# Cross attention of a decoder layer: probabilities times values for two steps in one run, and where two tiles of weights are cast

## The chip, the cores and the metric

The kernel runs on the eight cores of one Trainium2 chip. Each core takes 4 of the 32 batches and does the whole layer for them; the cores do not exchange data. The metric is the device time of the slowest core, in microseconds (us). A core has five engines that each run their own instructions in order and meet only at semaphores: TensorE (PE in the profile; its weight loads are PEld), VectorE (DVE), ScalarE (ACT), GpSimd (POOL) and SyncE (SP), which here starts transfers.

## The reference, cut to what matters

A post-norm decoder layer over 32 sequences of 100 tokens, width 512, in float32: self attention, cross attention over 1444 context tokens, gated feed-forward. The change is in the second and third of them.

```python
def cross(x, ctx):                         # 32 query heads of 16, 8 key heads, 4 query heads share one
    q = heads(rmsnorm(x, ln_w) @ wq.T); k = heads(ctx @ wk.T); v = heads(ctx @ wv.T)
    attn = softmax(einsum('bhqd,bhkd->bhqk', q, k) / sqrt(16), axis=-1)
    return merge(einsum('bhqk,bhkd->bhqd', attn, v)) @ wo.T

def ffn(x):                                # weights are int32 in -128..127, each row with a scale
    h = silu(x @ gate.T * gs) * (x @ up.T * us)       # 512 -> 1792
    return h @ down.T * ds

x = layernorm(x + self_attention(x))
x = layernorm(x + cross(x, ctx))
x = layernorm(x + ffn(x))
```

## The kernel before, in words

Three functions follow one another: `encode` (self attention, and keys, values and queries of the cross attention), `attend` (the cross attention and its norm) and `feed_forward`.

**attend** works on 8 parts, one for each batch and half of its key heads. A part is cut into 12 steps (k = 0 to 11) of 120 or 121 keys, 96 steps in all. In step s of part h:

- `scores(s, 0)` and `scores(s, 1)` (L1311): two matmuls for each of two pairs of key heads, 120 keys x 400 (4 query heads x 100 tokens) each, into `c_ps_st`, which has one place for each pair. Before it writes a place, TensorE waits until the exponentials of the step before have been read from it (`exp_done`).
- ScalarE takes the exponential of each pair (L1408) into `c_prob`. `c_prob` has two slots, by s modulo 2; before step s writes, `values(s - 2)` must be done (`pv_done`).
- `values(s - 1)` (L1326, matmuls on L1334): probabilities times values of the step before, four matmuls in the program, one for each key head. Their weights are 17 columns wide, and their outputs start at partitions 0, 32, 64 and 96 of `c_ps_pv`, so the four run side by side. Being float32, each stands in the trace as two, so a step shows eight.
- Between them stand matmuls of a later part's scores, whose maxima must be known before that part's exponentials: `take_maximum` (L1289, matmul on L120, the last of a pair three matmuls on L125). VectorE reduces each (L1438). They run through three banks of `c_ps_mx`, used in turn by all other small work too: the use i waits until use i - 3 was read (`mx_read`). There are 38 maxima for a part, three in most steps and four in steps 1 and 7. Part 0 must also make up those of part 1, six or seven to a step until step 6. From part 6, step 7 on there are none left.
- Other work has fixed steps: in step 1 the output of the part before is turned (L1343) after ScalarE copied it (L1400), in step 7 the maxima are turned (L1308), and in every second part the projection follows (turn in step 2, twelve matmuls in step 4, norm in 6, turn in 7).

TensorE's order within a step is written in the loop that starts at L1378: scores of pair 0, up to two maxima, scores of pair 1, one more piece, `values`, and then a fourth maximum if there is one. VectorE reads in the same order. Beside this, each of the 42 int32 weight tiles of the feed-forward is loaded once in `attend` to see how large its values are (ScalarE, L1422), and those of `gate` and `up` below tile number `EARLY` are then cast by GpSimd (L1549) and kept in `gate_h` and `up_h`.

**feed_forward** takes 14 tiles of 128 hidden units. It loads the `down` tiles and the `gate` and `up` tiles from `EARLY` on (again) and casts them on ScalarE (L1760): after the activation of tile t, `down` t, and for the first tiles one late tile as well, so that no tile is cast later than it is used.

Of the kernel before, what the change touches and what calls it, by code (L numbers as in the profile page):

```python
# [11 lines left out]
F32 = mybir.dt.float32  # L12
# [7 lines left out]
BATCH, SEQ, HID = ALL_BATCHES // CORES, 100, 512  # L20
# [3 lines left out]
KV = 8  # L24
REP = HEADS // KV
FFN = 1792
EARLY = 12
P = 128
CH = HID // P
EPS = 1e-5  # L30
# [8 lines left out]
KTN = [UN[k // UT] // UT for k in range(UNITS * UT)]  # L39
KT = len(KTN)  # L40
K0 = [sum(KTN[:k]) for k in range(KT)]
KTW, UW = max(KTN), max(UN)
# [8 lines left out]
GROUPS = 2 * PAIRS  # L51
# [988 lines left out]
def attend(nc, vaug, kst0, qst0, qrest0, qparts, kparts, x1_in, wo, gate_in, up_in, down_in, size_scratch, x2, x2T_h, x2T_l, gate_h, up_h, low_flag):  # L1040
# [9 lines left out]
    with ExitStack() as ctx:  # L1050
        def sb(name, shape, dt):
            return ctx.enter_context(nc.sbuf_tensor("c_" + name, shape, dt))

        def sem(name):
            return ctx.enter_context(nc.semaphore("c_" + name))
# [3 lines left out]
        STEPS = PARTS * KT  # L1059
        LEAD = 5  # L1060
        LATE = 1
        QB = 2
        TILES = FFN // P

# [6 lines left out]
        def square_at(i):  # L1071

            return 8 + (i - CH) * 19 // 10

        def to_keep(i):

            kind, at, _ = PIECES[i]
            return kind == "wo" or kind != "down" and at < EARLY

        def kept(i):  # L1080

            return sum(to_keep(n) for n in range(i + 1))
# [6 lines left out]
        kst = [kst0] + [sb(f"kst{i}", [P, PAIRS, CTX], F32R) for i in range(1, SLOTS)]  # L1089
        qst = [qst0] + [sb(f"qst{b}", [P, KV // 2, COLS], F32R) for b in range(1, QB)]  # L1090
        qrest = [qrest0] + [sb(f"qrest{b}", [P, KV // 2, REST_COLS], F32R) for b in range(1, QB)]
        prob = sb("prob", [KTW, 2, GROUPS, REP * SEQ], F32)
        pmax = sb("pmax", [P, 2, PAIRS, FULL, UNITS], F32)
        prest = sb("prest", [UNITS * REST, 2, PAIRS], F32)
        nmax = sb("nmax", [P, PAIRS * FULL], F32)
# [29 lines left out]
        ps_st = ctx.enter_context(nc.psum_tensor("c_ps_st", [P, PAIRS, 2, 512], F32))  # L1125
# [4 lines left out]
        const_done = sem("const_done")  # L1130
        q_zeroed = [sem(f"q_zeroed{b}") for b in range(QB)]
        k_ones = [sem(f"k_ones{i}") for i in range(SLOTS)]
        kst_in = [sem(f"kst_in{i}") for i in range(SLOTS)]
        qst_in = [sem(f"qst_in{b}") for b in range(QB)]
        mx_full = sem("mx_full")
# [10 lines left out]
        pv_done = sem("pv_done")  # L1146
# [25 lines left out]
        def taken_by(s):  # L1172

            if s < KT - LEAD:
                return MAXIMA + max(0, -(-(s + 1 - LATE) * MAXIMA // (KT - LEAD - LATE)))
            return min(PARTS * MAXIMA, MAXIMA + -(-(s + 1 + LEAD) * MAXIMA // KT))
# [45 lines left out]
        def _(sp):  # L1222
# [8 lines left out]
            def load_queries(b):  # L1231
                if b < QB:
                    sp.wait_ge(q_zeroed[b], 2)
                else:

                    for i in range(PAIRS):
                        sp.wait_ge(st_full[i], KT * HALVES * (b - QB + 1))
                load_query_stacks(nc.sync, qst[b % QB], qrest[b % QB], qparts, b, qst_in[b % QB])
# [43 lines left out]
        def _(pe):  # L1282
# [42 lines left out]
            def values(s):  # L1325

                h, k = divmod(s, KT)
                b, part = divmod(h, HALVES)
                if k == 0 and h > 0:
                    pe.wait_ge(pv_read, h)  # L1330
                for pair in range(PAIRS):
                    pe.wait_ge(exp_done[pair], s + 1)
                for c in range(GROUPS):
                    done = nc.tensor.matmul(ps_pv[32 * c:32 * c + VW, 0:REP * SEQ], vaug[0:KTN[k], b, k, GROUPS * part + c, :],  # L1334
                                            prob[0:KTN[k], s % 2, c, :], start=k == 0, stop=k == KT - 1)
                done.then_inc(pv_done, 1)

            def turn_outputs(h):
# [38 lines left out]
            for s in range(STEPS + 1):  # L1377
                parts = step_work(s) if s < STEPS else [[]] * 4  # L1378
                if s < STEPS:
                    scores(s, 0)  # L1380
                for kind, at in parts[0] + parts[1]:
                    fill[kind](at)
                if s < STEPS:
                    scores(s, 1)
                for kind, at in parts[2]:
                    fill[kind](at)
                if s > 0:
                    values(s - 1)
                for kind, at in parts[3]:
                    fill[kind](at)  # L1390
            for kind, at in last:
# [2 lines left out]
        @block.scalar  # L1394
        def _(act):
            def read_output(h):
                act.wait_ge(pv_done, KT * (h + 1))
                if h > 0:
                    act.wait_ge(o_full, h)
                nc.scalar.copy(oT[:, :], ps_pv[:, 0:REP * SEQ]).then_inc(pv_read, 1)  # L1400

            for s in range(STEPS):
                h, k = divmod(s, KT)
                for pair in range(PAIRS):
                    act.wait_ge(st_full[pair], s + 1)
                    if s >= 2:
                        act.wait_ge(pv_done, s - 1)
                    nc.scalar.activation(prob[0:KTN[k], s % 2, 2 * pair:2 * pair + 2, :], ps_st[0:KTN[k], pair, :, 0:REP * SEQ],  # L1408
                                         ACT.Exp).then_inc(exp_done[pair], 1)
                if k == 0 and h > 0:  # L1410
                    read_output(h - 1)
                for i in range(CH, len(PIECES)):
                    if square_at(i) + 1 == s and i + STAGES < len(PIECES):

                        act.wait_ge(squared, i - CH + 1)
                        act.wait_ge(piece_kept, kept(i))
                        load_piece(nc.scalar, i + STAGES)
                    if square_at(i) == s:
                        act.wait_ge(piece_in[i % STAGES], 16 * (i // STAGES + 1))
                        if i > CH:  # L1420
                            act.wait_ge(squared, i - CH)
                        nc.scalar.activation(squares[:, :], stage[:, i % STAGES, :], ACT.Square, accum_out=size[:, i - CH:i - CH + 1]  # L1422
                                             ).then_inc(squared, 1)
            read_output(PARTS - 1)
# [153 lines left out]
def feed_forward(nc, y, x2, x2T_h, x2T_l, gate_h, up_h, low_flag, gate_in, gscale, up_in, uscale, down_in, dscale, y_out):  # L1578
# [6 lines left out]
    with ExitStack() as ctx:  # L1585
# [12 lines left out]
        for tile in range(TILES):  # L1598
            WEIGHTS.append(("down", tile))
            late = EARLY + tile // 2  # L1600
            if late < TILES:
# [4 lines left out]
        down_h = sb("down_h", [P, TILES, HID], F32R)  # L1606
        late_h = sb("late_h", [P, 2, TILES - EARLY, HID], F32R)
        raw = sb("raw", [P, 2, PIECES, HID], I32)
# [43 lines left out]
        def high(kind, tile):  # L1652
            if kind == "down":
                return down_h[:, tile, :]
            if tile >= EARLY:
                return late_h[:, ("gate", "up").index(kind), tile - EARLY, :]
            return (gate_h if kind == "gate" else up_h)[:, tile, :]
# [181 lines left out]
def program(nc, x, xT, ctxT, wqkv, bqk, bv, wout, bout, wqT, lnw, wkvT, head_mask, wo, gate, gscale, up, uscale, down, dscale, y):  # L1839
# [8 lines left out]
    with ExitStack() as ctx:  # L1848
# [25 lines left out]
        x2T_l = sb("x2T_l", [P, CH, TOK], F32R)  # L1874
        gate_h = sb("gate_h", [P, EARLY, HID], F32R)
        up_h = sb("up_h", [P, EARLY, HID], F32R)
# [53 lines left out]
```

## Time and profile before

| | |
|---|---|
| three runs | 614.92, 619.14 and 627.01 us, median 619.14 |
| span of the profiled execution, slowest core | 608.8 us; the other cores 596.4 to 608.2 |
| own time of the profiled execution | not listed; the shortest run shown lies 6.1 us above the span, the median 10.3 |
| TensorE | busy 521.5 us, 86% of the span |
| VectorE, ScalarE, GpSimd | 334.8 us (55%), 288.3 (47%), 147.4 (24%) |
| `attend` in the profiled core | about 242 to 521 us; steps with maxima until 473.5, without until 507 |
| feed-forward | about 527 to 609 us |

The page's line of the granted clock reads 8 or 9 tenths in most slices of 15.2 us, 7 and 5 in those from 228 to 259 us, where `attend` starts, and 8 and 5 from 502 to 533 us, between its last steps and the feed-forward. A busy share is a mean: VectorE's 55% is 79% in part 1 of `attend`. The times of a row in the timeline are its start, and the time from the start of its first instruction to the end of its last; starts are measured, ends of matmuls are modelled, so the argument goes by starts.

### The profile page before, as it was taken

How to read it: one execution, taken by the hardware profiler on the slowest of the kernel's cores; microseconds unless marked ns; L12 is line 12 of the kernel's file. 1: busy time of each engine (PE TensorE's matmuls, PEld its weight loads, DVE VectorE, ACT ScalarE, POOL GpSimd, SP SyncE). 2: the span in 40 equal slices, each digit the busy share in tenths (PEclk: the TensorE clock that was granted, in tenths of full speed). 3: DMA queues.
4: the chain of work that ended last, by engine and by line, in shares of the span. 5: the costliest groups of instructions: out<-in, count | busy, mean ns of one | idle time of the engine just before them, and what ended most of it. 6: DMA issues, size and time to landing. Idle time of an engine off the chain costs nothing. (4 is left out here: it accounts for less than half of the span.)

```text
span 608.8 us, 8698 instructions; the slowest of 8 cores (596.4 to 608.8 us)
## 1 busy us (share of the span) xinstructions
PE 521.5 (86%) x3161; PEld 354.5 (58%) x3161; DVE 334.8 (55%) x591; ACT 288.3 (47%) x467; POOL 147.4 (24%) x179
## 2 busy tenths in 40 slices
PE   2679898699898874599999999999999996499992
PEld 2667666577666653255556555655556433488881
DVE  2344355443476652398777877877777202143336
ACT  3210554444444121246777677767775882132220
POOL 1130676876465211610000101010100000000005
PEclk9889999999998987599999999999999998599997
DMA  8680364583652016961719172754511400242101
GB/s 183 144 261 7 99 201 133 153 145 114 154 164 67 33 48 105 164 135 40 121 56 163 39 128 67 117 104 88 103 54 52 46 5 2 87 139 52 53 0 54
DMA packets 35080, 59.01 MB, mean 97 GB/s; under 512 B 9929, under 2 KB 20874, under 8 KB 35034
## 3 DMA queue, kind: packets, MB, share of 16 engines
q1 hardware_dynamic: 29418, 48.18, 36.1%
q10 hardware_dynamic: 5616, 10.23, 6.5%
q8 instruction: 27, 0.44, 0.3%
q14 instruction: 19, 0.16, 0.1%
HBM read 49.10 MB, written 9.19 MB: 96 GB/s over the span
## 5 line engine op out<-in xcount | busy, mean ns | idle before, releaser
L1408 ACT ACTIVATE c_prob<-c_ps_st 120x800 f32<-120x800 f32 (+1 forms) x192 | 156.6, 838 | 84.0 <-PE c_ps_st L1320 80.7
L1438 DVE TENSOR_REDUCE c_pmax<-c_ps_mx 128x1 f32<-128x480 f32 (+1 forms) x252 | 150.6, 651 | 42.7 <-PE c_ps_mx L120 41.9
L1334 PE MATMUL c_ps_pv<-c_prob,vaug 120*17 120x400 f32 (+1 forms) x768 | 83.8, 509 | 0.4 <-ACT c_prob L1408 0.4
L1000 POOL TENSOR_TENSOR e_cx_l<-e_cx_f,e_cx_h 128x480 fp32r<-128x480 f32 (+1 forms) x48 | 60.7, 1276 | 44.6 <-ACT e_cx_h L762 43.5
L120 PE MATMUL c_ps_mx<-c_kst,qst 96*128 96x480 f32 (+3 forms) x108 | 39.9, 422 | 7.2 <-DMA c_kst<-kparts_scratch 6.5
L1320 PE MATMUL c_ps_st<-qst,c_kst 128*120 128x400 f32 (+1 forms) x144 | 41.2, 367 | 0.0
L72 PE MATMUL e_ps_x<-e_xT_h,e_w_h 128*128 128x400 f32 (+2 forms) x64 | 24.1, 376 | 19.9 <-DVE e_w_l L828 9.3
L1549 POOL CAST gate_h<-c_stage 128x512 fp32r<-128x512 int32 x12 | 7.4, 613 | 129.5 <-DMA c_stage<-gate 129.5
L1320 PEld LDWEIGHTS c_ps_st<-qst,c_kst 128*120 128x120 f32 (+1 forms) x144 | 23.6, 182 | 22.2 <-issue 19.9
L1789 DVE SCALAR_TENSOR_TENSOR f_hid<-f_ps_u,f_us,f_act_g 128x400 f32<-128x400 f32 x14 | 8.9, 634 | 50.2 <-PE f_ps_u L1719 50.2
L762 ACT CAST e_cx_h<-e_cx_f 128x480 fp32r<-128x480 f32 (+1 forms) x36 | 21.3, 598 | 24.9 <-PE e_ps_v L642 24.9
L120 PEld LDWEIGHTS c_ps_mx<-c_kst,qst 96*128 96x128 f32 (+1 forms) x108 | 20.3, 195 | 20.7 <-DVE c_pmax L1438 10.4
L1334 PEld LDWEIGHTS c_ps_pv<-c_prob,vaug 120*17 120x17 f32 (+1 forms) x768 | 12.8, 95 | 28.1 <-issue 15.1
L1767 ACT ACTIVATE f_act_g<-f_ps_g,f_gs 128x400 f32<-128x400 f32 x14 | 8.3, 595 | 43.8 <-PE f_ps_g L1719 43.8
L1320 PE MATMUL c_ps_st<-c_qst,kst 128*120 128x400 f32 (+1 forms) x96 | 27.4, 370 | 0.1
L1320 PE MATMUL c_ps_st<-c_qst,c_kst 128*120 128x400 f32 (+1 forms) x96 | 27.1, 375 | 0.2
L955 DVE TENSOR_REDUCE e_pmax<-e_ps_x 128x1 f32<-128x480 f32 (+1 forms) x36 | 22.8, 654 | 8.2 <-PE e_ps_x L120 8.0
L72 PEld LDWEIGHTS e_ps_x<-e_xT_h,e_w_h 128*128 128x128 f32 x64 | 14.7, 229 | 21.4 <-issue 10.8
L1422 ACT ACTIVATE c_squares<-c_stage 128x512 f32<-128x512 int32 x42 | 26.2, 624 | 0.1
L1320 PEld LDWEIGHTS c_ps_st<-c_qst,c_kst 128*120 128x120 f32 (+1 forms) x96 | 14.8, 182 | 18.1 <-ACT c_prob L1408 9.7
L120 PE MATMUL c_ps_mx<-kst,c_qst 128*128 128x480 f32 (+3 forms) x72 | 25.0, 398 | 0.1
L120 PE MATMUL c_ps_mx<-c_kst,c_qst 128*128 128x480 f32 (+3 forms) x72 | 24.9, 399 | 0.0
(213 smaller groups left out, 1076.0 us busy)
## 6 DMA issues: line engine op xcount, KB each, us to landing
e_cx_f<-ctxT SPq DMA_DIRECT2D x32, 240.0 KB, 4.0
c_kst<-kparts_scratch SPq DMA_DIRECT2D x30, 180.5 KB, 7.1
e_cx_f<-ctxT SPq DMA_DIRECT2D x16, 242.0 KB, 3.1
f_stage<-down SPq DMA_DIRECT2D x14, 256.0 KB, 2.7
c_stage<-gate ACTq DMA_DIRECT2D x13, 256.0 KB, 3.0
c_stage<-up ACTq DMA_DIRECT2D x13, 256.0 KB, 2.6
c_stage<-down ACTq DMA_DIRECT2D x13, 256.0 KB, 2.9
kst<-kparts_scratch SPq DMA_DIRECT2D x18, 180.5 KB, 6.6
```

The costliest lines, as they stand in the source:

```text
L72: nc.tensor.matmul(out, ah, bh, start=n == 0, stop=False)
L120: return nc.tensor.matmul(out[:, 0:UN[unit]], queries[:, tile * P:(tile + 1) * P], keys[:, U0[unit]:U0[unit] + UN[unit]], start=True, stop ...
L762: nc.scalar.copy(cx_h[:, n % CX, 0:w], cx_f[:, n % CF, 0:w]).then_inc(act_high, 1)
L955: nc.vector.reduce_max(pmax[:, pair, tile, unit:unit + 1], scores[:, 0:UN[unit]], AX.X).then_inc(x_read[ring.bank(s)], 1)
L1000: nc.gpsimd.tensor_tensor(cx_l[:, n % CX, 0:w], cx_f[:, n % CF, 0:w], cx_h[:, n % CX, 0:w].bitcast(F32), ALU.subtract).then_inc(cx_split, 1)
L1320: done = nc.tensor.matmul(ps_st[0:KTN[k], pair, group, 0:REP * SEQ], kst[h % SLOTS][:, pair, K0[k]:K0[k] + KTN[k]], qst[h // HALVES % QB][ ...
L1334: done = nc.tensor.matmul(ps_pv[32 * c:32 * c + VW, 0:REP * SEQ], vaug[0:KTN[k], b, k, GROUPS * part + c, :], prob[0:KTN[k], s % 2, c, :], ...
L1408: nc.scalar.activation(prob[0:KTN[k], s % 2, 2 * pair:2 * pair + 2, :], ps_st[0:KTN[k], pair, :, 0:REP * SEQ], ACT.Exp).then_inc(exp_done[ ...
L1422: nc.scalar.activation(squares[:, :], stage[:, i % STAGES, :], ACT.Square, accum_out=size[:, i - CH:i - CH + 1]).then_inc(squared, 1)
L1438: nc.vector.reduce_max(out, scores, AX.X).then_inc(mx_read, 1)
L1767: nc.scalar.activation(act_g[:, tile % 2, :], ps_g[:, tile % 2, 0:TOK], ACT.Silu, scale=gs[:, tile:tile + 1]).then_inc(g_act, 1)
L1789: nc.vector.scalar_tensor_tensor(hid[:, i, :], ps_u[:, i, 0:TOK], us[:, tile:tile + 1], act_g[:, i, :], ALU.mult, ALU.mult).then_inc(hid_d ...
```

## The change

Probabilities now have three slots (`PROBS`), and `values` no longer runs in every step. In each step with an even number s (from 2 on, 96 with it) it runs for s - 2 and then s - 1, without anything between them (`RUN = 2`). ScalarE waits, before it writes slot s modulo 3, for `values(s - 3)`. The place for it within a step stays. `EARLY` goes from 12 to 10: GpSimd casts four tiles fewer in `attend` (`gate` and `up`, 10 and 11), and `feed_forward` loads and casts these four on ScalarE, one more after each of tiles 4 to 7.

```diff
-EARLY = 12
+EARLY = 10
...
         LEAD = 5
         LATE = 1
+        RUN = 2
+        PROBS = RUN + 1
...
-        prob = sb("prob", [KTW, 2, GROUPS, REP * SEQ], F32)
+        prob = sb("prob", [KTW, PROBS, GROUPS, REP * SEQ], F32)
...
                 for c in range(GROUPS):
                     done = nc.tensor.matmul(ps_pv[32 * c:32 * c + VW, 0:REP * SEQ], vaug[0:KTN[k], b, k, GROUPS * part + c, :],
-                                            prob[0:KTN[k], s % 2, c, :], start=k == 0, stop=k == KT - 1)
+                                            prob[0:KTN[k], s % PROBS, c, :], start=k == 0, stop=k == KT - 1)
...
-                if s > 0:
-                    values(s - 1)
+                if s > 0 and s % RUN == 0:
+                    for done in range(s - RUN, s):
+                        values(done)
...
-                    if s >= 2:
-                        act.wait_ge(pv_done, s - 1)
-                    nc.scalar.activation(prob[0:KTN[k], s % 2, 2 * pair:2 * pair + 2, :], ps_st[0:KTN[k], pair, :, 0:REP * SEQ],
+                    if s >= PROBS:
+                        act.wait_ge(pv_done, s - PROBS + 1)
+                    nc.scalar.activation(prob[0:KTN[k], s % PROBS, 2 * pair:2 * pair + 2, :], ps_st[0:KTN[k], pair, :, 0:REP * SEQ],
```

Three places show it in TensorE's order. In the rows, `c_ps_st` is written by `scores`, `c_ps_mx` by maxima and small work, `c_ps_pv` by `values`. The first place is steps 3 and 4 of part 1, two plain steps, before:

```order
L1320 MATMUL c_ps_st<-qst,c_kst 121x400 x2
L120 MATMUL c_ps_mx<-c_kst,c_qst 128x480 x2
L1320 MATMUL c_ps_st<-qst,c_kst 121x400 x2
L120 MATMUL c_ps_mx<-c_kst,c_qst 128x484
L1334 MATMUL c_ps_pv<-c_prob,vaug 17x400 x4
L1320 MATMUL c_ps_st<-qst,c_kst 120x400 x2
L120 MATMUL c_ps_mx<-c_kst,c_qst 128x480 x2
L1320 MATMUL c_ps_st<-qst,c_kst 120x400 x2
L120 MATMUL c_ps_mx<-c_kst,c_qst 128x484
L1334 MATMUL c_ps_pv<-c_prob,vaug 17x400 x4
```

and now:

```order
L1322 MATMUL c_ps_st<-qst,c_kst 121x400 x2
L120 MATMUL c_ps_mx<-c_kst,c_qst 128x480 x2
L1322 MATMUL c_ps_st<-qst,c_kst 121x400 x2
L120 MATMUL c_ps_mx<-c_kst,c_qst 128x484
L1322 MATMUL c_ps_st<-qst,c_kst 120x400 x2
L120 MATMUL c_ps_mx<-c_kst,c_qst 128x480 x2
L1322 MATMUL c_ps_st<-qst,c_kst 120x400 x2
L120 MATMUL c_ps_mx<-c_kst,c_qst 128x484
L1336 MATMUL c_ps_pv<-c_prob,vaug 17x400 x8
```

The `values` of step 3 has moved behind that of step 4, so step 3 goes from its last maximum straight to the scores of step 4. The second place is steps 7 and 8 of part 1, from the scores of pair 1 in step 7 on, before:

```order
L1320 MATMUL c_ps_st<-qst,c_kst 120x400 x2
L120 MATMUL c_ps_mx<-kst,c_qst 128x480
L1334 MATMUL c_ps_pv<-c_prob,vaug 17x400 x4
L120 MATMUL c_ps_mx<-kst,c_qst 128x484
L1320 MATMUL c_ps_st<-qst,c_kst 120x400 x2
L120 MATMUL c_ps_mx<-kst,c_qst 128x480 x2
L1320 MATMUL c_ps_st<-qst,c_kst 120x400 x2
L120 MATMUL c_ps_mx<-kst,c_qst 128x484
L1334 MATMUL c_ps_pv<-c_prob,vaug 17x400 x4
```

and now:

```order
L1322 MATMUL c_ps_st<-qst,c_kst 120x400 x2
L120 MATMUL c_ps_mx<-kst,c_qst 128x480
L120 MATMUL c_ps_mx<-kst,c_qst 128x484
L1322 MATMUL c_ps_st<-qst,c_kst 120x400 x2
L120 MATMUL c_ps_mx<-kst,c_qst 128x480 x2
L1322 MATMUL c_ps_st<-qst,c_kst 120x400 x2
L120 MATMUL c_ps_mx<-kst,c_qst 128x484
L1336 MATMUL c_ps_pv<-c_prob,vaug 17x400 x8
```

The `values` that stood between the third and the fourth maximum of step 7 is now at the end of step 8. The third place is in part 7, where no maxima are left, four steps before:

```order
L1320 MATMUL c_ps_st<-c_qst,c_kst 120x400 x4
L1334 MATMUL c_ps_pv<-c_prob,vaug 17x400 x4
L1320 MATMUL c_ps_st<-c_qst,c_kst 120x400 x4
L1334 MATMUL c_ps_pv<-c_prob,vaug 17x400 x4
L1320 MATMUL c_ps_st<-c_qst,c_kst 120x400 x4
L1334 MATMUL c_ps_pv<-c_prob,vaug 17x400 x4
L1320 MATMUL c_ps_st<-c_qst,c_kst 120x400 x4
L1334 MATMUL c_ps_pv<-c_prob,vaug 17x400 x4
```

and now:

```order
L1322 MATMUL c_ps_st<-c_qst,c_kst 120x400 x4
L1336 MATMUL c_ps_pv<-c_prob,vaug 17x400 x8
L1322 MATMUL c_ps_st<-c_qst,c_kst 120x400 x8
L1336 MATMUL c_ps_pv<-c_prob,vaug 17x400 x8
L1322 MATMUL c_ps_st<-c_qst,c_kst 120x400 x8
L1336 MATMUL c_ps_pv<-c_prob,vaug 17x400 x8
```

There the scores of two steps stand together, and so do their `values`.

## Rows read from the trace of the kernel before

**Rows 1.** Page and windows: span; us, busy us by engine, PEclk, DMA share, GB/s.
```profile
span 608.8 us, 8698 instructions; the slowest of 8 cores (596.4 to 608.8 us)
...
288.80:319.60 30.80, 30.80 (x197) 17.53 (x193) 24.43 (x47) 23.88 (x38) 2.55 (x5) 1.00 0.45 89
...
483.30:507.00 23.70, 23.08 (x157) 9.11 (x156) 1.29 (x5) 20.81 (x30) 0.00 (x0) 1.00 0.10 8
534.00:596.00 62.00, 62.00 (x312) 54.39 (x310) 21.28 (x41) 15.90 (x29) 0.00 (x0) 1.00 0.20 59
```

**Rows 2.** Timeline (start us, us, engine, line): one plain step, step 5 of part 1.
```profile
301.29 0.52 PE L1334 MATMUL c_ps_pv<-c_prob,vaug 121*17 121x400 f32 x4
...
301.73 0.63 PE L1320 MATMUL c_ps_st<-qst,c_kst 128*120 128x400 f32 x2
...
302.20 0.59 PE L120 MATMUL c_ps_mx<-c_kst,c_qst 128*128 128x480 f32 x2
302.40 1.64 ACT L1408 ACTIVATE c_prob<-c_ps_st 120x800 f32<-120x800 f32 x2 [0.73 <-PE c_ps_st L1320]
...
302.63 0.53 PE L1320 MATMUL c_ps_st<-qst,c_kst 128*120 128x400 f32 x2
...
303.00 0.38 PE L120 MATMUL c_ps_mx<-c_kst,c_qst 128*128 128x484 f32 x1
...
303.31 0.87 PE L1334 MATMUL c_ps_pv<-c_prob,vaug 120*17 120x400 f32 x8
```

**Rows 3.** Timeline and line query, self attention: two adjoining runs of the same form.
```profile
67.33 0.54 PE L624 MATMUL e_ps_s<-e_pT,e_vself 100*17 100x100 f32 x16
...
L624 PE MATMUL e_ps_s<-e_pT,e_vself x256: 249/249/262, 64.6 to 194.1; 100*17 100x100 f32 x128
```

**Rows 4.** Timeline, part 1, steps 1 and 2: outputs turned, fourth maximum.
```profile
291.60 0.63 PE L1320 MATMUL c_ps_st<-qst,c_kst 128*121 128x400 f32 x2
...
294.24 2.49 DVE L1438 TENSOR_REDUCE c_pmax<-c_ps_mx 128x1 f32<-128x480 f32 x4
...
294.41 0.19 PEld L120 LDWEIGHTS c_ps_mx<-c_kst,c_qst 128*128 128x128 f32 x1 [0.66 <-DVE c_otok L1474]
...
296.20 0.13 PEld L1334 LDWEIGHTS c_ps_pv<-c_prob,vaug 121*17 121x17 f32 x8 [0.30 <-ACT c_prob L1408]
```

**Rows 5.** Timeline, part 1, steps 7 and 8: maxima turned, fourth maximum.
```profile
306.92 0.63 PE L1320 MATMUL c_ps_st<-qst,c_kst 128*120 128x400 f32 x2
...
310.00 2.90 DVE L1438 TENSOR_REDUCE c_pmax<-c_ps_mx 128x1 f32<-128x480 f32 x5
...
310.68 0.19 PEld L120 LDWEIGHTS c_ps_mx<-kst,c_qst 128*128 128x128 f32 x1 [0.25 <-DVE c_pmax L1438]
...
311.69 0.87 PE L1334 MATMUL c_ps_pv<-c_prob,vaug 120*17 120x400 f32 x8
```

**Rows 6.** Timeline, part 0: its first run at the low clock, then reductions of steps 4 and 5.
```profile
253.73 1.54 PE L1334 MATMUL c_ps_pv<-c_prob,vaug 121*17 121x400 f32 x8
...
265.45 3.12 DVE L1438 TENSOR_REDUCE c_pmax<-c_ps_mx 128x1 f32<-128x484 f32 x5
```

**Rows 7.** Timeline, steps without maxima: the first, two in the middle, the last.
```profile
473.48 0.63 PE L1320 MATMUL c_ps_st<-c_qst,kst 128*120 128x400 f32 x2
...
492.32 1.57 ACT L1408 ACTIVATE c_prob<-c_ps_st 120x800 f32<-120x800 f32 x2 [0.51 <-PE c_ps_st L1320]
...
493.38 1.19 PE L1320 MATMUL c_ps_st<-c_qst,c_kst 128*120 128x400 f32 x4
493.94 0.28 PEld L1320 LDWEIGHTS c_ps_st<-c_qst,c_kst 128*120 128x120 f32 x2 [0.28 <-ACT c_prob L1408]
...
504.27 1.19 PE L1320 MATMUL c_ps_st<-c_qst,c_kst 128*120 128x400 f32 x4
```

**Rows 8.** Line query and waits, feed-forward: min/median/max ns; us waited, times, longest.
```profile
L1760 ACT CAST f_late_h<-f_stage x4: 617/622/622, 532.3 to 544.9; 128x512 fp32r<-128x512 int32 x4
...
ACT f_act_g L1767 <- PE f_ps_g L1719: 43.8, 13, 3.7
```

## The prediction

> **What bounds the kernel now.** I read the busy time by stretch first. In part 1 TensorE is busy all 30.8 us, VectorE 24.4, ScalarE 23.9; in the steps without maxima TensorE 23.1 of 23.7 and ScalarE 20.8; in the feed-forward TensorE all of 62 [rows 1]. So TensorE sets the pace, but busy is not streaming: a matmul's record covers its way through the array, and what a step costs is read from the starts. One plain step [rows 2]: scores at 301.73, two maxima after 0.47, scores of pair 1 after 0.43, third maximum after 0.37, `values` after 0.31 and the next scores 0.80 behind it: 2.38 us. Two matmuls of scores take 0.37 in the middle but 0.47 behind `values`; two maxima take 0.43, so one 0.2, but `values` starts 0.31 behind one. A group of four in `values` takes 0.35 (the eight cover 0.87, four alone 0.52) and the scores follow 0.44 after the second. So `values` costs 0.70 of streaming, and **a turn** to the four-abreast form and back costs 0.11 + 0.10 + 0.10 = 0.31.
>
> The second thing to see is what stands behind TensorE. The first exponential starts 0.67 after the step's scores [rows 2], and two take 1.64, one 0.84: it is done 1.51 after them. A load of scores that waited for an exponential starts 0.05 after its end (493.94 against 492.32 + 1.57) [rows 7]. There is one place per pair, so the scores of the next step can't start before 1.56. Today that is hidden: without `values` a step would be 0.47 + 0.43 + 0.37 + 0.20 = 1.47.
>
> **The change, part by part.** I count in pairs, an odd step and the even one behind it, since the run of two now stands at the end of the even one.
>
> *The run.* 96 runs of one become 48 of two, and the last two were adjoining already, so 47 turns go. The price of the second half of a run is not in the trace of this form. The nearest rows are the self attention's [rows 3]: sixteen of the same kind of matmul, two groups of eight behind each other, cover 0.54, one lasts 0.25, so the fourth group of four starts 0.29 after the first, under 0.10 for each, no more at the seam of the two groups than within one. So I take 0.70 for the second half, nothing for the seam. The upper bound is a load laid bare at each seam, 0.10 as in the scores behind `values` (0.47 against 0.37), 4.7 us in all; below nothing is excluded, since the groups of four would have to go faster than 0.35 each.
> The Trainium skill speaks against this change here ("TensorE: Matmul & The Clock Gate", Part 3): it says a weight load overlaps running matmuls only where the group of rows differs, and here all four use the same rows. By that rule each seam would show its load; the row of the self attention does not agree with it.
>
> *Plain pairs.* The odd step has no `values`. Its scores start at 0, and those of the even step would come at 1.47, but wait for the exponential until 1.56, and then pay the 0.47 form too. From there the even step runs as before to `values`, 1.58 later: 3.14. Then 0.70 + 0.80: the pair takes 4.64 where it took 4.76, **-0.12**, not -0.31. VectorE needs six reductions of 0.57 in that time and ScalarE four exponentials and at most two squares, about 3.3 + 1.6, one of which lies in the run: neither is late. Such pairs: 2 in part 0, 4 in each of parts 1 to 5, 2 in part 6: 24, **-2.9 us**.
>
> *Steps 1 and 2.* Before, the fourth maximum was loaded 2.81 after the scores [rows 4]. The row names VectorE's reading of the outputs, but the use three before it is the second maximum, read long ago: it stood behind `values`. Without that it starts 0.6 earlier, and the next wait is VectorE. It reads the turned outputs until about 294.3, then reductions follow from 294.24 on, each 0.57 later; the last maximum of step 2 needs that of the fourth, done at 294.24 + 0.57 + 0.65 = 295.46. Load 0.05 later, 0.10 bare, 0.31 to the run: 295.92 where it was 296.20. So the run comes 0.28 earlier and is 0.70 longer: **+0.42**, in parts 1 to 6: **+2.5 us**. `values` in step 1 was hiding part of VectorE's work.
>
> *Steps 7 and 8.* The load at 310.68 waits for the reduction that began at 310.00 [rows 5], which follows VectorE's five operations on the turned maxima. None of that depends on `values`, so removing it in step 7 leaves this load where it is, and with it the run at 311.69. All 0.70 is added: **+0.70**, parts 0 to 5: **+4.2 us**.
>
> *Part 0.* Until step 6 VectorE is the bound: five reductions in 3.12 [rows 6], where 4 x 0.57 + 0.65 is 2.93. The 0.19 is what one `values` starves it of. A run of two starves it 0.70 more, an odd step not at all: +0.51 for steps 3 and 4, and for 5 and 6. In step 1 the run is at the low clock (granted 0.5, the 1.2 GHz level), 1.54 long [rows 6]; without it VectorE sets the pace again and I give back 1.1 of about 1.6, since more of step 2 then lies before the clock rises. With the run of two in step 2, -0.4. Together **+0.6 us**, with 1.7 of doubt either way.
>
> *Steps without maxima.* From 473.48 to 504.27 there are 16, 30.8 us for 8 pairs [rows 7], 3.85 each. Nothing fills the odd step now: scores at 0 and 0.47, exponentials from 0.67 to 0.67 + 1.57 = 2.24. The even step's scores wait until 1.56 and its pair 1 until 2.29; the run starts about 0.56 later at 2.85 and takes 0.70 + 0.80: 4.35 for each pair, 34.8: **+4.0 us**. The last run, steps 94 and 95, stays as it was.
>
> *Waits and queues.* The exponential's new wait, for `values` three steps back, ends before the scores it also needs, as TensorE's order has them behind that run: nothing queues behind it on ScalarE. The copy of the outputs comes as long after the run as now.
>
> *Feed-forward.* Four casts of 0.62 on ScalarE, which waits there 43.8 us for TensorE [rows 8], and four loads of 256 KB on SP's queue, with the DMA share at 0.20 [rows 1]: nothing. Were that cover gone, the casts cost 2.5 us. Four casts fewer on GpSimd, idle nearly everywhere in `attend` (2.55 of 30.8 us): nothing.
>
> **Sum:** -2.9 + 2.5 + 4.2 + 0.6 + 4.0 = **+8.4 us**. The profiled span of 608.8 becomes 617.2. The median of the runs shown, 619.14, lies 10.3 above that span; with the same distance the time is **627.5 us**, 1.4% more. The change saves 14.6 us of turns and loses 23 by taking away what filled waits.
>
> **The rivals.**
> A: the waits don't bite, and all 47 turns are won: 47 x 0.31 = 14.6 us, 604.5. For it: TensorE busy throughout. Against it: the exponential's 1.56 against 1.47, and three banks that VectorE empties at its own pace. 0.08, with all that ends better than -3 us.
> B, slower: the seam is not free. It is the same mechanism that makes scores 0.47 behind `values`, at 47 seams; at 0.10 each the time is 632.2. It passes 2% from 0.085 for each seam. For it: the loads of the third group must go in while the second streams, with 400 columns and not 100. Against it: rows 3. 0.13. The Trainium skill's rule above gives this case.
> C: in the steps without maxima TensorE waits a quarter of each pair, and the granted clock falls to 0.5 as it did where `attend` starts. There `values` takes 1.54 and not 0.87: 1.3 more for a run of two, and eight score matmuls about 0.15 more each, 20 us in 8 pairs: 648. Against it: in part 1 the clock held at 1.00, and no wait here is over 0.8 us. 0.04.
> D: gain and loss cancel, within 3 us of 619: if VectorE is ahead by more than I read in steps 1, 2, 7 and 8. The change then does nothing that can be seen. 0.15.
>
> **How the numbers follow.** The forecast, +3 to +13 us, has 0.60. About 2%, 12.4 us, is what a measurement can tell from no change. Faster: most of A, 0.06. Slower: B and C, 0.17. Same: 0.77. The range: if the waiting scores cost nothing in the 24 plain pairs (0.19 each, 4.6 us) the time is 623; the seam adds 4.7 at most, 632; part 0 adds or takes 1.7; down to 616 it takes in most of D.
>
> **What would show it.** In the profile after: runs of sixteen on `values` that cover about 1.57 us; plain pairs of 4.64 with the even step's scores waiting for ScalarE; steps 7 and 8 longer by 0.70; pairs of 4.35 in part 7; the feed-forward unchanged. It is wrong if sixteen cover more than 1.65, if the odd steps 1 and 7 lose as much as `values` took there, or if part 7 keeps 3.85 for a pair.

## The result and the profile after

The changed kernel is slower by somewhat more than one per cent. It took 627.6 us (median; 624.2 to 631.14) against 620.93 for the kernel before beside it, a ratio of 1.018 [1.010, 1.026]. Measured again in more rounds: 621.62 (620.66 to 623.25) against 614.25, 1.0127 [1.0077, 1.0177]. So the change is slower, clear of no change, and by less than 2%; 1.8% was at the high side, and the second interval is the better figure. Ratios and intervals here go by fast runs alone (in some executions the cores of one die show a lower granted clock and take some per cent longer), so a ratio need not be the quotient of the two medians beside it.

In the profiled execution of 624.5 us the slowest core's span is 622.7 us, where [rows 1] have 608.8. These 13.9 us are more than the change costs, since core 4 also started `attend` 9.6 us after the median core. So I compare by the median of the eight cores: from the first matmul of `scores` to the last it took 262.8 us before and 272.2 after (+9.4). `attend` starts 0.8 later, the stretch from the last scores to the feed-forward is 0.8 shorter (22.0 to 21.2), and the feed-forward takes 69.3 for 69.2. All the time lies in the steps of `attend`. (The two medians of the repeat are 7.4 us apart; its interval, 4.7 to 10.9 us, holds both figures.)

The page's head, and its group for the exponential (busy and mean ns, then idle time before it and what ended it):

```profile
span 622.7 us, 8702 instructions; the slowest of 8 cores (607.1 to 622.7 us)
...
PE 521.5 (84%) x3161; PEld 358.6 (58%) x3161; DVE 331.6 (53%) x591; ACT 287.4 (46%) x471; POOL 145.1 (23%) x175
...
L1411 ACT ACTIVATE c_prob<-c_ps_st 120x800 f32<-120x800 f32 (+1 forms) x192 | 155.1, 837 | 97.1 <-PE c_ps_st L1322 96.2
```

TensorE's busy time is the same 521.5 us as before, in a longer span: nothing was added to its work but waiting. ScalarE waits 97.1 us ahead of its exponentials, before it was 84.0.

Windows of core 4 (us, then busy time of PE, PEld, DVE, ACT and POOL, the granted clock, DMA share, GB/s), part 1 with one step more, and the steps without maxima, both as in [rows 1]:

```profile
295.20:326.60 31.40, 30.77 (x193) 17.75 (x192) 23.71 (x47) 23.09 (x38) 2.57 (x5) 1.00 0.46 87
...
496.00:520.20 24.20, 20.80 (x144) 9.04 (x142) 1.29 (x5) 18.91 (x28) 0.00 (x0) 1.00 0.01 1
```

Part 1 shows TensorE idle 0.63 us, where the row before shows none. In the steps without maxima it is busy 20.80 of 24.20, where it was 23.08 of 23.70, and the granted clock stays at its upper level.

A plain pair, steps 3 and 4 of part 1, by the timeline (start, us, engine, line; in brackets the idle time before and its releaser):

```profile
304.46 0.63 PE L1322 MATMUL c_ps_st<-qst,c_kst 128*121 128x400 f32 x2
...
305.12 1.63 ACT L1411 ACTIVATE c_prob<-c_ps_st 121x800 f32<-121x800 f32 x2 [1.40 <-PE c_ps_st L1322]
...
306.01 0.28 PEld L1322 LDWEIGHTS c_ps_st<-qst,c_kst 128*120 128x120 f32 x2 [0.28 <-ACT c_prob L1411]
...
306.48 0.62 PE L120 MATMUL c_ps_mx<-c_kst,c_qst 128*128 128x480 f32 x2
...
306.94 0.53 PE L1322 MATMUL c_ps_st<-qst,c_kst 128*120 128x400 f32 x2
...
307.61 1.54 PE L1336 MATMUL c_ps_pv<-c_prob,vaug 121*17 121x400 f32 x16
307.96 0.12 PEld L1336 LDWEIGHTS c_ps_pv<-c_prob,vaug 121*17 121x17 f32 x4 [0.22 <-issue]
...
308.30 0.12 PEld L1336 LDWEIGHTS c_ps_pv<-c_prob,vaug 121*17 121x17 f32 x4 [0.22 <-issue]
...
309.08 0.28 PEld L1322 LDWEIGHTS c_ps_st<-qst,c_kst 128*120 128x120 f32 x2 [0.66 <-issue]
```

The run of two covers 1.54 for sixteen, 0.67 more than eight [rows 2]: the second half costs what a half costs, and no load is bare within it (0.12 for four, each group under the matmuls of the one before). The even step's load of scores at 306.01 is released by ScalarE, 1.55 after the odd step's scores, as forecast, and the pair takes 309.08 - 304.46 = 4.62.

Steps 7 and 8 of part 1, same view:

```profile
314.14 0.62 PE L1322 MATMUL c_ps_st<-qst,c_kst 128*120 128x400 f32 x2
...
317.21 2.91 DVE L1441 TENSOR_REDUCE c_pmax<-c_ps_mx 128x1 f32<-128x480 f32 x5
...
317.90 0.19 PEld L120 LDWEIGHTS c_ps_mx<-kst,c_qst 128*128 128x128 f32 x1 [0.68 <-DVE c_pmax L1441]
...
318.90 1.54 PE L1336 MATMUL c_ps_pv<-c_prob,vaug 120*17 120x400 f32 x16
...
320.36 0.28 PEld L1322 LDWEIGHTS c_ps_st<-qst,c_kst 128*120 128x120 f32 x2 [0.67 <-issue]
```

VectorE's reductions start 3.07 after the scores (3.08 in [rows 5]), and `values` 4.76 after them, where it was 4.77. Nothing came earlier, though step 7 no longer has a `values`, and the run is longer by its second half.

Two steps without maxima:

```profile
503.07 0.99 PE L1322 MATMUL c_ps_st<-c_qst,c_kst 128*121 128x400 f32 x4
503.73 3.13 ACT L1411 ACTIVATE c_prob<-c_ps_st 121x800 f32<-121x800 f32 x4 [0.68 <-PE c_ps_st L1322]
504.62 0.28 PEld L1322 LDWEIGHTS c_ps_st<-c_qst,c_kst 128*120 128x120 f32 x2 [0.90 <-ACT c_prob L1411]
...
505.35 0.28 PEld L1322 LDWEIGHTS c_ps_st<-c_qst,c_kst 128*120 128x120 f32 x2 [0.44 <-ACT c_prob L1411]
505.90 0.13 PEld L1336 LDWEIGHTS c_ps_pv<-c_prob,vaug 121*17 121x17 f32 x8 [0.27 <-issue]
...
507.37 0.65 PEld L1322 LDWEIGHTS c_ps_st<-c_qst,c_kst 128*120 128x120 f32 x4 [0.66 <-issue]
```

The loads wait twice for an exponential, in the place where `values` stood [rows 7]; the pair takes 4.30. In the feed-forward the casts are eight now, and ScalarE still waits 40.3 us for TensorE (43.8 in [rows 8]):

```profile
L1763 ACT CAST f_late_h<-f_stage x8: 619/620/622, 547.5 to 577.8; 128x512 fp32r<-128x512 int32 x8
```

### The profile page after: what moved, and what is told of

Same layout as the page of the kernel before. It is cut to its first block and busy times, and to the rows that moved or that the text cites. A ratio compares the mean times of both kernels' runs of the same rounds, so it can differ in the third digit from the quotient of the medians.

```text
span 622.7 us, 8702 instructions; the slowest of 8 cores (607.1 to 622.7 us)
## 1 busy us (share of the span) xinstructions
PE 521.5 (84%) x3161; PEld 358.6 (58%) x3161; DVE 331.6 (53%) x591; ACT 287.4 (46%) x471; POOL 145.1 (23%) x175
## 5 line engine op out<-in xcount | busy, mean ns | idle before, releaser
L1411 ACT ACTIVATE c_prob<-c_ps_st 120x800 f32<-120x800 f32 (+1 forms) x192 | 155.1, 837 | 97.1 <-PE c_ps_st L1322 96.2
L1441 DVE TENSOR_REDUCE c_pmax<-c_ps_mx 128x1 f32<-128x480 f32 (+1 forms) x252 | 148.0, 650 | 51.4 <-PE c_ps_mx L120 51.4
L1336 PE MATMUL c_ps_pv<-c_prob,vaug 120*17 120x400 f32 (+1 forms) x768 | 75.1, 508 | 0.6 <-ACT c_prob L1411 0.6
L120 PE MATMUL c_ps_mx<-c_kst,qst 96*128 96x480 f32 (+3 forms) x108 | 41.4, 431 | 9.2 <-DMA c_kst<-kparts_scratch 6.7
L1336 PEld LDWEIGHTS c_ps_pv<-c_prob,vaug 120*17 120x17 f32 (+1 forms) x768 | 17.7, 97 | 36.4 <-issue 31.7
L72 PEld LDWEIGHTS e_ps_x<-e_xT_h,e_w_h 128*128 128x128 f32 x64 | 14.4, 225 | 22.9 <-issue 10.3
L1770 ACT ACTIVATE f_act_g<-f_ps_g,f_gs 128x400 f32<-128x400 f32 x14 | 8.3, 595 | 40.4 <-PE f_ps_g L1722 40.3
L828 DVE TENSOR_TENSOR e_w_l<-e_stage,e_w_h 128x1024 fp32r<-128x1024 f32 x10 | 13.0, 1329 | 25.2 <-ACT e_w_h L735 25.1
```

Of the source, the lines that this page charges most:

```text
L72: nc.tensor.matmul(out, ah, bh, start=n == 0, stop=False)
L120: return nc.tensor.matmul(out[:, 0:UN[unit]], queries[:, tile * P:(tile + 1) * P], keys[:, U0[unit]:U0[unit] + UN[unit]], start=True, stop ...
L1411: nc.scalar.activation(prob[0:KTN[k], s % PROBS, 2 * pair:2 * pair + 2, :], ps_st[0:KTN[k], pair, :, 0:REP * SEQ], ACT.Exp).then_inc(exp_d ...
L1441: nc.vector.reduce_max(out, scores, AX.X).then_inc(mx_read, 1)
```

## Experiments

All rest on one measure: the length of a pair of steps (an odd one and the next even one), from first scores to first scores, added up for each group of pairs the prediction made, median of the eight cores, in us.

| kernel | 24 plain | 6 of steps 1, 2 | 6 of steps 7, 8 | 3 of part 0 | 8 without maxima | all |
|---|---|---|---|---|---|---|
| before | 128.0 | 33.8 | 35.9 | 31.7 | 30.6 | 260.0 |
| after | 125.0 | 36.6 | 41.5 | 32.1 | 34.9 | 270.1 |
| e_best | 125.0 | 33.8 | 35.9 | 31.6 | 30.5 | 256.7 |
| e_split | 133.1 | 37.8 | 42.7 | 32.9 | 34.9 | 281.3 |
| e_half_after | 124.8 | 36.5 | 40.0 | 32.2 | 29.8 | 263.3 |
| e_half_dve | 124.6 | 33.8 | 35.0 | 29.2 | 34.9 | 257.6 |
| e_half_both | 120.1 | 33.9 | 35.0 | 28.8 | 29.8 | 247.6 |
| e_k78 | 125.0 | 36.6 | 35.9 | 32.2 | 34.9 | 264.6 |
| e_k1 | 125.0 | 33.8 | 41.6 | 32.2 | 34.9 | 267.4 |
| e_tail | 125.0 | 36.6 | 40.0 | 32.4 | 30.5 | 264.3 |

Of the runs from e_split to e_tail all but e_k78 have one timed execution each (e_split 635.20 us, e_half_after 622.81, e_half_dve 612.61, e_half_both 604.72, e_k1 620.49, e_tail 618.26); what they show is read from the groups, not from these times.

(The plain pairs include those that carry the projection or the turn of an output, so their mean is above 4.76. Part 0's are the pairs of steps 1 to 6. The last column is the sum of the five medians; the whole stretch of the 47 pairs takes 260.1 before and 269.6 after in the median core.)

Against before, the change gave 3.0 in the plain pairs and took 2.8, 5.6, 0.4 and 4.3.

**e_best: runs of two only where nothing waits.** In steps 1, 7, in part 0 up to step 6 and in the steps without maxima `values` runs as before.

```diff
+def waits_for_next(s):
+    h, k = divmod(s, KT)
+    return s % 2 == 1 and s < STEPS and not (k in (1, 7) or s < 7 or s >= 6 * KT + 7)
...
-                if s > 0 and s % RUN == 0:
-                    for done in range(s - RUN, s):
+                if s > 0 and not waits_for_next(s):
+                    for done in range(s - 1 - (s > 1 and waits_for_next(s - 1)), s):
                         values(done)
```

> Runs of two only in the plain pairs (24 of them); single runs as before in steps 1 and 2, 7 and 8, in part 0 up to step 6 and in the steps without maxima. Three slots and EARLY = 10 stay. My theory: the loss of the change is where `values` filled a wait, so this keeps only the gain. Plain pairs take 125.0 us in all (as in the change), the other groups their lengths before (33.8, 35.9, 31.7, 30.6), steps 94 and 95 apart: 257 us where the kernel before has 260.0 and the change 270.1; 0.5% faster than before. Rival (three slots or their place in memory cost time by themselves): the single groups stay longer than before. Rival (turns are free, and the plain pairs gained by another cause): plain pairs back at 128.

Measured: 611.28 against 613.72 for before, 0.996 [0.992, 1.000]; in the trace every lost group is back at its length before, and the plain pairs keep their 3.0. It is ahead of both kernels, by 0.4% of before, at the edge of what is told apart. The page, and TensorE's row of a pair in part 1 whose neighbour step 8 has a run of one:

```profile
span 605.5 us, 8702 instructions; the slowest of 8 cores (591.7 to 605.5 us)
```

```profile
311.00 0.87 PE L1336 MATMUL c_ps_pv<-c_prob,vaug 120*17 120x400 f32 x8
...
311.80 0.62 PE L1322 MATMUL c_ps_st<-qst,c_kst 128*120 128x400 f32 x2
...
314.95 1.54 PE L1336 MATMUL c_ps_pv<-c_prob,vaug 120*17 120x400 f32 x16
...
316.42 0.62 PE L1322 MATMUL c_ps_st<-qst,c_kst 128*120 128x400 f32 x2
```

Step 8 ends with 0.80 for one `values`; the next pair takes 316.42 - 311.80 = 4.62, as in after.

**e_early: the kernel before with the later casts alone.**

```diff
-EARLY = 12
+EARLY = 10
```

> The kernel before with EARLY = 10 alone. My theory: no difference, all groups of steps within 0.2 us of before, feed-forward within 0.3 us. Rival (four casts and four loads more reach the path in the feed-forward): up to 2.5 us more, in the stretch between the first and the last matmul of the feed-forward.

Measured: 614.6, a ratio of 0.9998 [0.9956, 1.0041], and 260.0 in the steps. The four casts cost nothing. The other half of the change alone (three slots with `EARLY` at 12 or 11) was not run: the third slot takes 6.4 KB of each partition, where four tiles of weights give back 8.2 KB and two only 4.1.

**e_split: the run of two with a maximum in its middle.** In the even step the third maximum stands between `values(s - 2)` and `values(s - 1)`, so the order keeps the new places but gets its turns back.

```diff
+                if s > 0 and s % RUN == 0:
+                    values(s - 2)
                 for kind, at in parts[2]:
                     fill[kind](at)
                 if s > 0 and s % RUN == 0:
-                    for done in range(s - RUN, s):
-                        values(done)
+                    values(s - 1)
```

> The change with the third maximum (or the turn, projection or rest that stands there) of each even step put between the two `values` instead of ahead of them: the same steps wait for the same things, but 39 runs are two turns again (the steps without maxima have nothing to put between). My theory: a turn costs 0.31, so a plain pair takes 4.62 + 0.31 = 4.93, about 7.4 us more in the 24 plain pairs. Rival (what is saved by joining is a load, not the turn): 0.10 more for each. Rival (joining saves nothing, the plain pairs are shorter for another reason): 4.62.

Measured (core 3, a plain pair):

```profile
303.55 0.87 PE L1336 MATMUL c_ps_pv<-c_prob,vaug 121*17 121x400 f32 x8
304.34 0.49 PE L120 MATMUL c_ps_mx<-c_kst,c_qst 128*128 128x484 f32 x1
304.77 0.87 PE L1336 MATMUL c_ps_pv<-c_prob,vaug 121*17 121x400 f32 x8
305.56 0.44 PE L1322 MATMUL c_ps_st<-qst,c_kst 128*120 128x400 f32 x1
```

From the maximum to the second `values` it is 0.43 where two maxima behind each other are 0.2 apart. The 24 pairs grew by 8.1 us, 0.34 each (7.4 expected). 21 of them grew by 0.27 to 0.32; steps 5 and 6 of parts 2, 4 and 6, which have a wait for VectorE in the kernel before too, grew by 0.58. A turn in a plain pair is worth about what the prediction read, and it is the adjoining that removes it.

**e_k78, e_k1, e_tail: one losing place undone at a time.** As e_best, with the condition in the brackets of `not` being `k == 7 and s < 6 * KT`, `k == 1 and 0 < h < 7`, or `s >= 6 * KT + 7`.

> The change with single runs in steps 7 and 8 of parts 0 to 5 and runs of two everywhere else. My theory: `values` in step 7 filled TensorE's wait for VectorE, so the six pairs fall from 41.5 us to 35.9 (0.68 each, and 1.6 where the clock fell in step 8 of parts 2 or 4), all other groups stay; and with no wait laid bare in step 7 the granted clock stays at 1.00 from 260 to 490 us on all eight cores. Rival (the clock falls of itself in one or other of these windows, whatever the order): on some cores a window of 0.5 remains.

> The change with single runs in steps 1 and 2 of parts 1 to 6. My theory: these six pairs fall from 36.55 to 33.8 us, all other groups stay as in the change (125.0, 32, 34.9), the clock windows in steps 7 and 8 of parts 2 or 4 on some cores too. Rival (the loss there comes from the turned outputs waiting for a later copy, since the run ends later): it stays at 36.5.

> The change with single runs from step 7 of part 6 on. My theory: the eight pairs without maxima fall from 34.9 us to 30.6, the rest stays. Rival (the third slot makes the exponentials wait): they stay above 32.

Measured: each brought its own group back (41.5 to 35.9, 36.6 to 33.8, 34.9 to 30.5) and left the others, but for the clock told of below. e_k78 was also timed in more rounds: 617.02 against 615.44, and a ratio of 1.0066 [1.0022, 1.0110], about half of the change's 1.0127. The losses are separate and add up: 2.8 + 5.6 + 4.5. The third slot is no cause of them, as all these kernels keep it.

**e_half_after: exponentials over half of the columns.** My theory of the plain pairs was that the even step's scores wait for the exponential alone. With it half as long the second turn should come free. The rival: VectorE's reading of the banks holds it there as well.

```diff
-                    nc.scalar.activation(prob[0:KTN[k], s % PROBS, 2 * pair:2 * pair + 2, :], ps_st[0:KTN[k], pair, :, 0:REP * SEQ],
+                    cols = slice(0, REP * SEQ if s < PROBS else REP * SEQ // 2)
+                    nc.scalar.activation(prob[0:KTN[k], s % PROBS, 2 * pair:2 * pair + 2, cols], ps_st[0:KTN[k], pair, :, cols],
```

> The change with exponentials of 200 of the 400 columns from the fourth step on (half of the probabilities are left stale), so each lasts about 0.5 instead of 0.84. My theory: the scores of an even step wait for the exponential; with it done 0.34 earlier the odd plain step falls from 1.56 to 1.47 and the load is no longer bare: plain pairs 4.43 (0.19 less, 106.4 us for 24 where they took 125.0 with projections, so 120.4), and pairs without maxima from 4.31 to about 3.6. Rival (the wait is for VectorE's banks, or TensorE streams all the time): plain pairs stay at 4.62; pairs without maxima fall all the same.

Measured: the plain pairs stayed at 124.8, against 120.4 by my theory. It fell. The rows (core 3, a plain pair) say what took over:

```profile
289.81 0.63 PE L1322 MATMUL c_ps_st<-qst,c_kst 128*121 128x400 f32 x2
...
291.29 0.53 PE L1322 MATMUL c_ps_st<-qst,c_kst 128*120 128x400 f32 x2
...
291.97 0.19 PEld L120 LDWEIGHTS c_ps_mx<-c_kst,c_qst 128*128 128x128 f32 x1 [0.30 <-DVE c_pmax L1442]
```

The scores of the even step come after 1.48 now, not 1.55, but its second maximum waits for the reduction three uses back. With the odd step's three maxima and two more right behind them, TensorE reaches the bank before VectorE, which takes 0.57 for each, has emptied it. The steps without maxima, where there is no such second wait, did fall, from 34.9 to 29.8 (below the 30.6 of before, since half of the exponentials' own work is gone as well).

**e_half_dve and e_half_both: reductions over half of the columns, alone and with the exponentials.**

```diff
-                    out, scores = pmax[:, h % 2, pair, tile, unit:unit + 1], ps_mx[:, bank, 0:UN[unit]]
+                    out, scores = pmax[:, h % 2, pair, tile, unit:unit + 1], ps_mx[:, bank, 0:UN[unit] // 2]
...
-                    out, scores = prest[:, h % 2, pair:pair + 1], ps_mx[0:UNITS * REST, bank, 0:UR]
+                    out, scores = prest[:, h % 2, pair:pair + 1], ps_mx[0:UNITS * REST, bank, 0:UR // 2]
```

> The change with VectorE's reductions for the maxima over half the columns, exponentials whole. It completes the two by two: whole 125.0, half exponentials 124.75, both half 120.1. My theory: two waits end at the same time, so taking only this one away gives nothing in the plain pairs either (125, the odd step at 1.56); but steps 1 and 2 and steps 7 and 8, bound by VectorE, come down as with both (33.9 and 35.0), and the pairs without maxima stay at 34.9. Rival (VectorE alone bounds the plain pairs): they come down to about 120.

> The change with exponentials over half the columns from the fourth step on and with VectorE's reductions for the maxima over half the columns (wrong probabilities and maxima). With half exponentials alone the odd plain step fell from 1.56 to 1.48 but the even one rose from 3.07 to 3.14, so what I took for the exponential's wait alone has a second one behind it: the second maximum of the even step waits for the bank of the second one of the odd step. My theory now: with both shortened neither wait is left, and a plain pair takes 1.47 + 2.96 = 4.43, the 24 pairs 120.4 us instead of 124.8. Rival (TensorE streams or drains for all of the 4.62): it stays at 124.8.

Measured: the reductions alone leave the plain pairs too (124.6), both together bring them to 120.1. The place to look is the scores of pair 1 in the even step, the first work behind both waits. A plain pair of e_half_after (core 3, the pair above), then of e_half_dve (core 0):

```profile
292.29 0.53 PE L1322 MATMUL c_ps_st<-qst,c_kst 128*120 128x400 f32 x2
```

```profile
295.92 0.63 PE L1322 MATMUL c_ps_st<-qst,c_kst 128*121 128x400 f32 x2
...
297.48 0.28 PEld L1322 LDWEIGHTS c_ps_st<-qst,c_kst 128*120 128x120 f32 x2 [0.29 <-ACT c_prob L1411]
...
298.38 0.52 PE L1322 MATMUL c_ps_st<-qst,c_kst 128*120 128x400 f32 x2
```

Core 0 of the kernel with both:

```profile
294.17 0.63 PE L1322 MATMUL c_ps_st<-qst,c_kst 128*121 128x400 f32 x2
...
295.65 0.52 PE L1322 MATMUL c_ps_st<-qst,c_kst 128*120 128x400 f32 x2
...
296.44 0.52 PE L1322 MATMUL c_ps_st<-qst,c_kst 128*120 128x400 f32 x2
...
297.10 1.54 PE L1336 MATMUL c_ps_pv<-c_prob,vaug 121*17 121x400 f32 x16
...
298.57 0.44 PE L1322 MATMUL c_ps_st<-qst,c_kst 128*120 128x400 f32 x1
```

Counted from the start of the pair, these scores come after 2.48 us in the changed kernel (306.94 - 304.46), 2.48 with halved exponentials, 2.46 with halved reductions and 2.27 with both. No load waits in the last, and the pair takes 4.40. 128.0 - 120.1 is 0.33 for each pair: the whole turn of 0.31 is won, and only then. (The kernel before was not run with halved reads. In its trace, core 6, a load of scores or of a maximum waits for such a read in three of the plain pairs alone, steps 5 and 6 of parts 2, 4 and 6, 0.24 us each.) So two waits hold the same place in a plain pair, one for ScalarE's exponential and one for VectorE's reading of a bank; either alone holds it nearly as long as both, and together they keep back 0.19 to 0.21. The other groups separate cleanly: halved reductions bring back steps 1 and 2 (33.8) and 7 and 8 (35.0) and part 0 (29.2; the last two fall below their lengths before, as the reductions themselves are shorter), and do nothing for the steps without maxima (34.9); halved exponentials do the reverse.

**e_again: the changed kernel once more.**

> The change once more, in more rounds, since the first measurement left 1.8% with an interval from 1.0 to 2.6%. The steps of the cross attention are 10.1 us longer in the trace and nothing else is: 1.6% of the time before, so I expect a ratio of 1.016, between 1.012 and 1.020. Rival (something outside the steps is slower too): above 1.02.

Measured: 1.0127 [1.0077, 1.0177], at the low end of what was expected, and the same lengths of groups within 0.2 us (269.9 in all).

## Why the prediction was right or wrong

The forecast was 627.5 us and no difference over 2%; the median came at 627.6. That nearness is luck. The first of its two parts, the span, was forecast at 617.2 and came at 622.7, as core 4 started late; the second, the distance from the span to the median time, was taken as 10.3 and was 4.9 (627.6 - 622.7). The two misses cancel. The prediction took that distance from a profiled execution whose own time was not listed; here the execution's time, 624.5, lies 1.8 above its span. The medians measured side by side are 6.7 apart, those of the repeat 7.4. So the sum is to be judged by its terms, each in the median core.

- **Turn, 0.31:** held. e_split puts it at 0.27 to 0.32 in 21 of the plain pairs (0.58 in the other three, so 0.34 in the mean), e_half_both at 0.33. Of the pairs with steps 1 and 2 or 7 and 8, e_split adds 0.31 to 0.34 to most and 0.1 to steps 1 and 2 of parts 2, 4 and 6, where other waits take it in.
- **Run, 0.70 and no seam:** held; 1.54 for sixteen against 1.57 forecast. Rival B is out. The Trainium skill's rule ("TensorE: Matmul & The Clock Gate", Part 3), that a weight load overlaps running matmuls only where the group of rows differs, is not borne out here: all sixteen use the same rows, and the loads lie under the matmuls.
- **Plain pairs, -0.12 each, -2.9:** the size held (-3.0; 4.62 where a pair without other work took 4.73 to 4.76), half of the cause did not. The step that failed is "VectorE needs six reductions ... neither is late". Over the pair that is so, yet the six are not spread evenly: the first five start within 1.8 us on TensorE (304.92 to 306.69), and the second maximum of the even step meets a bank that is being read. The exponential's wait and this one happen to free the next scores at the same moment (2.46 and 2.48 after the pair's start), so the sum came out right.
- **Steps 1 and 2, +0.42:** in odd parts just that (5.40 to 5.82), in even parts 0.51, in all 2.8 for 2.5. e_half_dve shows that the waits are VectorE's, as forecast.
- **Steps 7 and 8, +0.70:** 0.68 in most (5.56 to 6.24 in odd parts, 6.65 to 7.33 in even ones), as forecast, by VectorE, which is what `values` had been hiding. But the group lost 5.6, not 4.2. The rest is the clock: in a core without a fall the six pairs lose about 4.0, and the median core has one fall of 1.6 (last section), a cost that the prediction did not have in this place.
- **Part 0, +0.6:** 0.4 by the group. Steps 3 and 4 lost 0.60 and 5 and 6 0.46 (forecast 0.51 each); steps 1 and 2 gained 0.7 (16.32 to 15.64), where -0.4 was forecast.
- **Steps without maxima, 4.35 a pair, +4.0:** seven pairs take 4.31, but the group lost 4.3. Half of the 0.3 more is the start: the core that was read took 30.8 there, the median core 30.6. The other half is that steps 1 and 2 of part 7 take 4.79 (4.19 before). The step that failed is to treat the eight pairs as alike. In that one a square stands ahead of the exponentials in ScalarE's queue (core 6):

```profile
490.01 0.49 ACT L1403 COPY c_oT<-c_ps_pv 128x400 f32<-128x400 f32 x1 [0.59 <-PE c_ps_pv L1336]
490.40 0.64 ACT L1425 ACTIVATE c_squares<-c_stage 128x512 f32<-128x512 int32 x1
...
491.02 1.56 ACT L1411 ACTIVATE c_prob<-c_ps_st 121x800 f32<-121x800 f32 x2
...
491.90 0.29 PEld L1322 LDWEIGHTS c_ps_st<-c_qst,c_kst 128*121 128x121 f32 x2 [0.85 <-ACT c_prob L1411]
```

The copy of the outputs and the square go ahead, the exponentials begin 1.14 after the scores of 489.88 and not 0.67, and the next scores wait 0.47 longer.
- **Casts, copy and ScalarE's new wait, nothing:** held (e_early, and 69.3 us of feed-forward).
- **Sum:** +8.4 against +9.4 from first to last scores. Rivals A and D are refuted: the waits bite, and they take more than the turns give. Rival C did not come about in its place: the clock stays at 1.00 in the steps without maxima on all eight cores, of the repeat too. But a fall of the clock appeared in another place, which no rival had (last section).

Of "saves 14.6 us of turns and loses 23" the runs show the second half best: undone place by place the losses go (e_best), and what is left of the saving is the 3.0 of the plain pairs.

## What to carry to other kernels

Work that stands between two waits is paid for by the waits: before moving it together to save a switch, write down for each place what ends the wait behind it, and join the runs only where nothing is bared. After naming the wait that a step would show, take it away in thought and look for the one that ends next; here a second one held the same place just as long, and shortening either alone bought under 0.5 us in 24 pairs, both 4.9.

## What the hardware did that was not expected

**TensorE's clock** fell within the steps of `attend`. In five of the eight cores of the changed kernel the granted clock went from 1.00 to 0.50 (2.4 to 1.2 GHz) once, in step 8 of part 2 or of part 4; between 260 and 490 us no core of the kernel before, of e_early, of e_best or of e_k78 did so. Windows of core 4, changed kernel: from within step 7 of part 2 into step 8, and what followed:

```profile
350.60:354.00 3.40, 2.49 (x10) 1.42 (x11) 3.23 (x10) 1.67 (x2) 0.62 (x1) 1.00 0.26 78
354.10:357.50 3.40, 3.40 (x20) 1.13 (x18) 1.98 (x4) 1.45 (x3) 0.00 (x0) 0.50 0.04 8
```

The same two stretches of the kernel before:

```profile
342.73:346.13 3.40, 3.22 (x18) 1.56 (x19) 3.23 (x10) 1.63 (x2) 0.60 (x1) 1.00 0.22 78
346.23:349.63 3.40, 3.40 (x23) 1.84 (x25) 2.94 (x6) 2.69 (x5) 0.00 (x0) 1.00 0.01 3
```

VectorE did the same 3.23 us of work in both; TensorE was busy 2.49 us with 10 matmuls where it had been busy 3.22 with 18. The difference is the `values` of step 7. After it the clock was low, and the run of two fell into that:

```profile
351.84 0.19 PEld L120 LDWEIGHTS c_ps_mx<-c_kst,qst 96*128 96x128 f32 x1 [0.55 <-DVE c_mrow_l L1461]
...
353.24 0.19 PEld L120 LDWEIGHTS c_ps_mx<-c_kst,qst 96*128 96x128 f32 x1 [0.88 <-DVE x2T_l L1488]
...
355.31 2.61 PE L1336 MATMUL c_ps_pv<-c_prob,vaug 120*17 120x400 f32 x16
```

Sixteen matmuls cover 2.61 and not 1.54, and step 8 takes 5.68 (357.85 - 352.17) where it takes 4.10 in cores without the fall: 1.6 us each time. No single wait of a load there was over 0.88 us. Where step 7 keeps its `values` (before, e_early, e_best, e_k78; 32 cores) no core showed it there. With the same steps 7 and 8 it came in five cores of the repeat, in seven of e_k1, in one of e_tail, in three of e_half_after and, in part 4, in four of e_split: with the changed kernel's five, 25 of 48 cores. It is not the lack of `values` as such: with that lack and halved reductions (e_half_dve, e_half_both; 16 cores), where step 7 of these parts takes 2.73 us instead of 3.23, no core fell there. So it goes with TensorE's waits for VectorE. It came in parts 2 and 4 alone, where step 7 also turns the normed rows; in parts 1, 3 and 5 step 7 takes 2.49 and the clock held. Why one core falls and another does not was not tried. The Trainium skill ("TensorE: Matmul & The Clock Gate", Part 1, on a second failure mode) tells of a kernel in which TensorE idles for short moments between groups of matmuls while it cycles through its output banks, and the clock goes back and forth; the trace agrees in kind, with waits for banks of 0.55 and 0.88 us ahead of the fall, though in a core of the changed kernel the clock fell once and did not go back and forth.
